# First score pair by halves of the contraction, first tanh and exp ahead of two copies, one copy moved to VectorE

## The diff under test

It does four things, all at the start of the kernel. TensorE's first score pair is no longer ordered by key tile with both contraction halves inside: half 0 is multiplied for both tiles and all three part products first, then half 1, each product waiting only for the part that it reads. VectorE splits half 0 of x_tran (`xt_half(0, 0)`) before it waits for the rstd of group 1, and half 1 after it, and the split of group 1 into its low part (`vl_ok`) comes behind the first `weigh`. ScalarE runs the first tanh and exp before the copy of group 1's high transposed part. The copy of its low transposed part is on VectorE, behind the second `weigh`. The number of matmuls is the same.

```diff
--- before.py
+++ after.py
@@ -450,14 +450,12 @@
                                            start=(i == 0 and k == 0), stop=(i == 2 and k == KD - 1))
                     mm.then_inc(xt_ok, 1)
 
-            def scores(b, h, u, wait_z=True, first=False):
+            def scores(b, h, u, wait_z=True):
 
                 if wait_z:
                     pe.wait_ge(z_ok, b * NP + 2 * h + u - 1)
                 for s in range(2):
                     for i, (jm, im) in enumerate(((xnTh, xtTh), (xnTl, xtTh), (xnTh, xtTl))):
-                        if first and s == 0 and i == 2:
-                            pe.wait_ge(xt_lo, KD)
                         for k in range(KD):
                             mm = pe.matmul(sc[:, u, s, :], tr(jm, h, k, (2 * u + s) * P, P), tr(im, b, k, 0, IB),
                                            start=(i == 0 and k == 0), stop=(i == 2 and k == KD - 1))
@@ -516,8 +514,22 @@
             pe.wait_ge(w_hi, 1)
             pe.wait_ge(w_lo, 1)
             xt_product(0)
+
+            def first_scores(kk, jm, im, start=False, stop=False):
+
+                for s in range(2):
+                    mm = pe.matmul(sc[:, 0, s, :], tr(jm, 0, kk, s * P, P), tr(im, 0, kk, 0, IB), start=start, stop=stop)
+                return mm
+            pe.wait_ge(xt_hi, 1)
+            first_scores(0, xnTh, xtTh, start=True)
+            first_scores(0, xnTl, xtTh)
+            pe.wait_ge(xt_lo, 1)
+            first_scores(0, xnTh, xtTl)
             pe.wait_ge(xt_hi, KD)
-            scores(0, 0, 0, wait_z=False, first=True)
+            first_scores(1, xnTh, xtTh)
+            first_scores(1, xnTl, xtTh)
+            pe.wait_ge(xt_lo, KD)
+            first_scores(1, xnTh, xtTl, stop=True).then_inc(scores_ok, 1)
             pe.wait_ge(xtf_ok, KD)
             scores(0, 0, 1, wait_z=False)
             transposes(1)
@@ -801,9 +813,12 @@
 
             def block0_step(g, v, first=False, last=False):
 
-                copy_xnT(g)
                 if first:
                     softexp(0, 0, fresh=True)
+                    act.wait_ge(tp_ok, 3)
+                    act.activation(xnTh[:, BLK:2 * BLK], tdst(1, 0), ACT.Copy).then_inc(tp_hi, 1)
+                else:
+                    copy_xnT(g)
                 softexp(2 * g - 1, 1, fresh=first)
                 if first:
                     xt_bias(g)
@@ -964,14 +979,18 @@
                                            rstd[:, u, t:t + 1], ALU.subtract, ALU.mult)
                 ins.then_inc(xn_ok, 1)
 
+            def xt_half(g, m):
+
+                ve.wait_ge(xtf_ok, KD * g + m + 1)
+                src = xtf[:, m * IB:(m + 1) * IB]
+                ve.tensor_copy(tr(xtTh, g, m, 0, IB), src).then_inc(xt_hi, 1)
+                ve.wait_ge(xt_hi, KD * g + m + 1)
+                ve.tensor_tensor(tr(xtTl, g, m, 0, IB), src, tr(xtTh, g, m, 0, IB), ALU.subtract).then_inc(xt_lo, 1)
+
             def xt_split(g):
 
                 for m in range(KD):
-                    ve.wait_ge(xtf_ok, KD * g + m + 1)
-                    src = xtf[:, m * IB:(m + 1) * IB]
-                    ve.tensor_copy(tr(xtTh, g, m, 0, IB), src).then_inc(xt_hi, 1)
-                    ve.wait_ge(xt_hi, KD * g + m + 1)
-                    ve.tensor_tensor(tr(xtTl, g, m, 0, IB), src, tr(xtTh, g, m, 0, IB), ALU.subtract).then_inc(xt_lo, 1)
+                    xt_half(g, m)
 
 
             def weigh(b, jp, u):
@@ -1092,16 +1111,19 @@
             ve.tensor_copy(xnTl[:, 0:BLK], tdst(0, 1)).then_inc(tp_lo, 1)
             ve.wait_ge(x_in[1], 16)
             x_stats(1, 1)
+            xt_half(0, 0)
             ve.wait_ge(rstd_ok, 2)
             ve.scalar_tensor_tensor(out=shift[:, :], in0=mv[:, 1, :, 0], scalar=-1.0, in1=rstd[:, 1, :],
                                     op0=ALU.mult, op1=ALU.mult).then_inc(shift_ok, 1)
-            xt_split(0)
-            ve.wait_ge(vh_ok, 2)
-            ve.tensor_tensor(vblock(1, VLO, D), xn_f[:, 1], vblock(1, 0, D), ALU.subtract).then_inc(vl_ok, 1)
+            xt_half(0, 1)
             ve.wait_ge(consts, 7)
             ve.wait_ge(lw_in[0], 16)
             weigh(0, 0, 0)
+            ve.wait_ge(vh_ok, 2)
+            ve.tensor_tensor(vblock(1, VLO, D), xn_f[:, 1], vblock(1, 0, D), ALU.subtract).then_inc(vl_ok, 1)
             weigh(0, 1, 1)
+            ve.wait_ge(tp_ok, 4)
+            ve.tensor_copy(xnTl[:, BLK:2 * BLK], tdst(1, 1)).then_inc(tp_lo, 1)
             ve.wait_ge(x_in[2], 16)
             x_stats(2, 0)
             split(0, 0, fresh=True)
```

## What the kernel has to compute

```python
def _L0_attn_ref(x, W, b):                 # x here is layernorm(x)
    x_tran = jnp.matmul(x, W) + b
    weights = jnp.einsum('bsd,btd->bst', x_tran, x)
    lw = _loc_weights(steps)               # 1/(|i-j| + eps), 0 on the diagonal
    weights = jnp.exp(jnp.tanh(weights * lw))
    weights = weights * off_diag
    weights = weights / (jnp.sum(weights, axis=-1, keepdims=True) + EPS)
    return jnp.matmul(weights, x)
...
x = x + _layernorm(_L0_attn_ref(_layernorm(x), W, b))
x = x + _layernorm(_L0_ffn_ref(_layernorm(x), gate_w, w1, b1, w2, b2))   # top 2 of 8 experts, routed by the sequence mean
```

## Baseline

| what | value |
|---|---|
| time, median of 3 runs | 1077.79 us (1076.16 to 1077.87) |
| time of the profiled execution | 1076.02 us, span 1074.2 us |
| granted TensorE clock, mean | 0.996 |
| PE (TensorE matmul) busy | 1056.6 us, 98% |
| DVE (VectorE) busy | 745.5 us, 69% |
| ACT (ScalarE) busy | 429.0 us, 40% |
| POOL (GpSimd) busy | 86.6 us, 8% |
| chain that ended last | PE 89%, DVE 6%, issue 3%, ACT 1% |

### One profiled run, no edit

The page is one execution under the profiler, slowest core; times in us unless marked ns, Lnnn a source line. Parts: engine busy times, 40 slices in busy tenths (PEclk is TensorE's granted clock), DMA queues, the critical chain, the costliest instruction groups (busy, mean ns, idle before and its releaser), DMA issues.

```text
span 1074.2 us, 19991 instructions
## 1 busy us (share of the span) xinstructions
PE 1056.6 (98%) x7393; PEld 710.9 (66%) x7393; DVE 745.5 (69%) x1150; ACT 429.0 (40%) x522; POOL 86.6 (8%) x81
## 2 busy tenths in 40 slices
PE   7999999999999999999999999999999999999998
PEld 4666666666666666666666666676666666666665
DVE  6999588578579579669668768777754554544546
ACT  5665433443443343343443343447323222222221
POOL 2223001001001002002002001020000000000001
PEclk9999999999999999999999999998999999999999
DMA  9000000000000000000000000005000000000001
GB/s 318 6 0 0 1 1 0 0 0 0 0 0 0 0 0 0 0 0 0 0 0 0 0 1 1 0 1 197 1 1 20 20 0 20 20 0 20 20 0 41
DMA packets 14506, 18.44 MB, mean 17 GB/s; under 512 B 1360, under 2 KB 13968, under 8 KB 14096
## 3 DMA queue, kind: packets, MB, share of 16 engines
q1 hardware_dynamic: 13584, 17.80, 4.8%
q10 hardware_dynamic: 896, 0.30, 0.1%
HBM read 13.87 MB, written 4.23 MB: 17 GB/s over the span
## 4 chain that ended last, share of the span: by engine, by line
PE 89%; DVE 6%; issue 3%; ACT 1%; POOL 0%; DMA 0%; DVEq 0%; ACTq 0%; POOLq 0%
PE sc L462 28%; PE sc L667 15%; PE acc L474 9%; PE acc L476 9%; PE acc L478 9%; PE acc L686 5%; PE acc L687 5%; PE acc L684 5%; PE sc L449 2%; DVE htot L1052 1%; DVE zbuf L980 1%; DVE ph L997 1%; DVE pl L999 1%; PE sc L435 0%; DMA xres<-in_L_attn_x_dram 0%
## 5 line engine op out<-in xcount | busy, mean ns | idle before, releaser
L768 ACT ACTIVATE zbuf<-zbuf 128x1024 f32<-128x1024 f32 x128 | 135.3, 1057 | 337.5 <-DVE zbuf L980 337.5
L474 PE MATMUL acc<-vmat,ph 128*128 (+1 forms) x976 | 265.9, 272 | 2.3 <-DVE pl L999 2.3
L476 PE MATMUL acc<-vmat,ph 128*128 (+1 forms) x976 | 266.9, 273 | 0.0
L478 PE MATMUL acc<-vmat,pl 128*128 (+1 forms) x976 | 265.2, 272 | 0.0
L980 DVE TENSOR_TENSOR zbuf<-sc,lw 128x1024 f32<-128x1024 f32 x128 | 156.6, 1224 | 148.1 <-PE sc L462 147.4
L999 DVE TENSOR_TENSOR pl<-ebuf,ph 128x1024 f16<-128x1024 f32 x124 | 170.1, 1372 | 4.3
L870 ACT ACTIVATE ebuf<-sc,b1sel 128x512 f32<-128x512 f32 x128 | 80.9, 684 | 210.0 <-PE sc L667 210.0
L462 PE MATMUL sc<-xtTh,xnTh 128*128 (+1 forms) x512 | 152.2, 379 | 3.9 <-DVE xtTh L972 2.3
L462 PE MATMUL sc<-xtTl,xnTh 128*128 (+1 forms) x512 | 152.3, 379 | 0.0
L462 PE MATMUL sc<-xtTh,xnTl 128*128 (+1 forms) x512 | 152.2, 379 | 0.0
L1315 DVE CAST ph<-ebuf 128x1024 f16<-128x1024 f32 x62 | 43.0, 694 | 142.4 <-PE acc L687 142.3
(11 more groups left out here) (209 smaller groups left out, 1079.9 us busy)
## 6 DMA issues: line engine op xcount, KB each, us to landing
lw<-in_L_ffn_w_dram SPq DMA_DIRECT2D x16, 256.0 KB, 5.4
xres<-in_L_attn_x_dram SPq DMA_DIRECT2D x7, 512.0 KB, 7.1
out_dram<-xres SPq DMA_DIRECT2D x7, 512.0 KB, 2.9
lw<-lflat SPq DMA_DIRECT2D x1, 1792.0 KB, 14.8
lw<-lflat SPq DMA_DIRECT2D x1, 1232.0 KB, 10.1
xn_f<-in_L_ffn_b_dram SPq DMA_DIRECT2D x1, 1024.0 KB, 9.6
lw<-lflat SPq DMA_DIRECT2D x1, 1008.0 KB, 4.8
out_dram<-xres SPq DMA_DIRECT2D x4, 128.0 KB, 1.7
```

What stands on the lines that cost most here:

```text
L474: pe.matmul(acc[:, t, 0:D + 1], ph[:, u, s * IB + t * P:s * IB + (t + 1) * P], vtile(jt, 0, D + 1), start=(start and s == 0), stop=False)
L476: pe.matmul(acc[:, t, 0:D], ph[:, u, s * IB + t * P:s * IB + (t + 1) * P], vtile(jt, VLO, D), start=False, stop=False)
L478: mm = pe.matmul(acc[:, t, 0:D + 1], pl[:, u, s * IB + t * P:s * IB + (t + 1) * P], vtile(jt, 0, D + 1), start=False, stop=(stop and s == 1))
L768: act.activation(zbuf[:, u], zbuf[:, u], ACT.Tanh).then_inc(tanh_ok, 1)
```

## On the chip

The edit hardly moved the run time (-0.31%).

The kernel after takes 1073.42 us (median of 7 runs, 1073.34 to 1073.56), the kernel before in the same comparison 1077.7 us (7 runs, 1076.15 to 1077.87): ratio 0.9969, 95% interval 0.9959 to 0.9978, so about 3.3 us less. The times of before are not spread evenly: 3 of the 7 lie near 1076.15 and 4 near 1077.8. Those of after lie within 0.22 us. The profiled executions, 1076.02 us before and 1073.34 us after, are 2.7 us apart.

What follows compares the result with a forecast made beforehand. The prediction took TensorE to bound the kernel, with two waits of 2.3 and 1.7 us capping the gain at 4.0. Group 1's scores starting 2.6 us earlier, taken off 1077.8, gave 1075.2 us, range 1073.6 to 1077.3.

Steps and rivals of the forecast that it cites:

- TensorE bounds the kernel, and only two waits matter: From group 1's first xt_product TensorE hardly waits; where the change acts, waits of 2.3 and 1.7 us cap the gain at 4.0.
- First wait: TensorE's 2.3 us wait for the transposed x_tran halves; splitting half 0 in VectorE's idle 1.12 us gains 2.2 to 2.3 us.
- Second wait: TensorE's 1.7 us wait for group 1's low transposed copy; its scores start at about 20.75 instead of 23.35, 2.6 us earlier.
- The way to a slower kernel: VectorE's first cast and subtraction held 1.8 us each by GpSimd's rstd step: loss of 1.0, 1078.8 us; slower by over 0.2% 0.04.
- the base of the sum: The whole kernel's time before, 1077.8 us, from which the 2.6 us gain was taken to reach 1075.2.

## Looking back

### Why the prediction of the gain was right and its time too high

The main cause of the measured outcome: TensorE starts the scores of group 1 at 20.64 us instead of 23.35. Most of it comes from VectorE splitting half 0 of x_tran in time in which it stood idle before, so that TensorE can multiply that half meanwhile: this part alone gave 2.1 us. The 2.71 us reach the end in full (spans 1074.2 and 1071.5 us, profiled executions 1076.02 and 1073.34 us). On top of it the change removes a fall of TensorE's clock that cost about half the executions of the kernel before another 1.6 us.

- **TensorE bounds the kernel, and only two waits matter: right.** Its busy time is 1056.6 us before and 1056.7 after. The first wait, 2.3 us, is gone; the second went from 1.7 to 1.1 us. Behind the scores of group 1 TensorE's waits are the same in both profiles within 0.2 us.
- **First wait, 2.2 to 2.3 us from splitting half 0 of x_tran while VectorE had been waiting for rstd: right in mechanism, slightly high in size.** The second `weigh` moved from 20.82 to 18.67 us, 2.15 us; the first scores started at 13.18 us (foretold 13.3). With the first score pair and the split by halves alone, all else as before, the kernel took 1074.03 us (ratio 0.9973, 0.9961 to 0.9984), 2.1 us below the lower level of before.
- **Second wait, 20.75 us for the start of group 1's scores: right, 20.64.** Its share is small. With only tanh and exp ahead of the copy, the low copy on VectorE and the low split behind the first `weigh`, the lower level fell from 1076.1 to 1075.5 us, 0.6 us less; this rests on the levels, as the ratio of that comparison (0.9995, 0.9986 to 1.0004) is not clear of 1. The two parts add: 2.1 and 0.6 are the 2.7 of the whole.
- **What of the second part carries it.** The low copy on VectorE does: back on ScalarE, behind the high copy, it makes the lower level 0.9 us longer (1074.3 against 1073.4). Tanh and exp ahead of the high copy do nothing by themselves: with the high copy first the kernel took the same 1073.42 us, since the high copy then ends earlier but VectorE's low copy ends where it did.
- **The way to a slower kernel, VectorE's cast and subtraction held for 1.8 us each beside the rstd power step on GpSimd: did not come.** The cast took 0.43 and the subtraction 0.69 us as elsewhere. GpSimd's step took 1.22 instead of 1.01 us beside them, and the shift came at 14.02 instead of 13.82 us. So 0.2 us was the price.
- **The step that failed: the base of the sum.** It took 2.6 us off the median, 1077.8, and came to 1075.2; the kernel took 1073.42, just under the low end of the range, 1073.6. But the 2.6 us was read from an execution of 1076.02 us, and that one and the median stand on different levels; both numbers were known beforehand. From 1076.1 the same sum gives 1073.5. That nothing of the upper level would be left was not foreseen. The prediction took the two waits, 4.0 us, as the cap of the gain and had no term for TensorE's clock; the medians fell by 4.3 us.
- **What the upper level is.** In the kernel before TensorE is idle for 2.25 us ahead of its first scores. The kernel before with only the copies and their order changed has the same idle time (2.26 us) and two levels too. In its profiled execution, on the upper level, the granted clock fell behind it from 1.00 (2.4 GHz) to 0.50 (1.2 GHz), from about 15.6 to 19 us; matmuls of 512 columns were issued every 0.43 us instead of 0.215, and the first `weigh` came 1.7 us later. Filling 0.9 us of that idle time in the kernel before with 16 transposes that nothing reads put all 11 runs on the lower level, 1075.79 to 1076.25 us, where 9 of 15 runs of the kernel before beside it stood at 1077.48 or more. The kernel before was not profiled on its upper level, but the mean granted clock of each run bears the fall out: over the two later comparisons it averages 0.9939 in the 19 runs on the upper level and 0.9956 in the 19 on the lower, and 3.4 us at half clock in 1076 us would lower it by 0.0016. The Trainium skill, "TensorE: Matmul & The Clock Gate", Part 1, gives 426.7 and 215.7 ns from start to start for 512 columns at the two clocks; the trace agrees, 0.43 and 0.215 us. It also says there that the gate follows how busy the engine has recently been; the run with the idle time filled bears that out.
- **Why the median moved by 4.3 and the ratio by 3.3 us.** The median of before fell on the upper level (4 of 7 runs). In two later comparisons 10 of 23 and 9 of 15 of its runs were up there. About half of 1.6 us and the 2.7 us make some 3.5 us on average, inside the interval of the ratio (0.9959 to 0.9978, that is 2.4 to 4.4 us).

### What to carry to other kernels

When a kernel's runs lie on two levels, find out on which one the profiled execution stands before a saving read from it is taken off the median. An idle stretch of TensorE can cost more than its length: where the granted clock falls behind it, the work there runs at half speed, and shortening the stretch or filling it with matmuls that nothing reads can give that back too. Here that was 1.6 to 1.8 us in about half the runs. In a chain that alternates between engines, look for the engine that waits for a slow neighbour (here 1.12 us for a power step) while an input of its next job already lies there.

### What the hardware showed that was not expected

The clock did not fall each time behind the same idle stretch. With 2.25 us of idle time in the kernel before, 4 of 7, 10 of 23 and 9 of 15 runs were on the upper level by their times. With 2.26 us (the kernel before with only the copies and their order changed) and with 2.03 us (the kernel after with the low copy back on ScalarE) it was 5 of 11 each. Behind the longest stretch between group 0's x_tran product and the scores of group 1 in the other kernels there were no such runs: 1.67 us (the halves alone, 7 runs), 1.37 and 1.67 us in one kernel (before with 16 transposes added, 11 runs), 1.11 us (12 runs, the kernel after and the one with the high copy first). The profile shows the fall itself in two executions only; for the others it is inferred from the distance of the levels and from the mean granted clock.

What decides, for one stretch, in which execution the clock falls stays open; nothing was run for that. The traces hold one difference that bears on it. Ahead of all this TensorE runs 64 transposes of the identity, the same in every kernel. Here they are in the kernel before (2.25 us idle, no fall behind it) and in the one with the copies alone (2.26 us idle, fall):

```profile
2.19 6.26 PE L503 MATMUL sc<-ident 128*128 128x128 f16 x64 [2.19 <-POOL identf L353]
2.18 5.25 PE L503 MATMUL sc<-ident 128*128 128x128 f16 x64 [2.18 <-POOL identf L353]
```

At first one starts every 0.11 us and later one every 0.055 us, for 128 columns a quarter of the 0.43 and 0.215 us that 512 columns took at 0.50 and at 1.00. The step comes at about 7.5 us in the first and 5.4 us in the second. The profile gives no granted clock below 1.00 there, so this is read from the spacing: the moment at which the clock first rises differs between executions by more than 2 us, while the idle stretch stays where it is. The other execution with a fall also has the early step (5.25 us for the 64, 2.03 us idle). An early step alone does not bring a fall: with 1.37 us idle (the added transposes, 5.26 us for the 64) and with 1.11 us (the high copy first, 5.05 us) there was none. Whether that moment decides, for one and the same stretch, is not shown: these are seven profiled executions of seven kernels.
